# VectorE's additions of x and bias in the first MoE: four halves spread over the eight tiles of a turn

## What was changed

The additions on four token tiles (128x1024 elements each) become two halves of two token tiles. They stand at tiles 1 and 3 (x) and 6 and 7 (bias) of a turn instead of 0 and 2; the statistics move from tiles 1 to 4 to tiles 0, 2, 4 and 5. The signal `xr_sum` is given after the second half of x. The number of VectorE steps in a turn rises from 20 to 22.

```diff
-                if a == 0:
+
+                def add(rows, what):
+                    z.run(v.tensor_tensor(xn[:, ds(n * 4 + rows, 2), 0:D], xn[:, ds(n * 4 + rows, 2), 0:D], what, ALU.add))
+
+                def stat(j):
+                    z.mark(v.bn_stats(zst[:, j, :], yb[:, ds(n * 4 + j, 1), :].rearrange("p o d -> p (o d)")))
+
+                if a in (0, 2, 4):
+                    stat(a // 2)
+                elif a == 1:
                     dve.wait_ge(sem("xr_in"), n * 16 + 16)
-                    z.run(v.tensor_tensor(xn[:, ds(n * 4, 4), 0:D], xr[:, :, :], xn[:, ds(n * 4, 4), 0:D], ALU.add))
+                    add(0, xr[:, 0:2, :])
+                elif a == 3:
+                    add(2, xr[:, 2:4, :])
                     dve.sem_inc(sem("xr_sum"), 1)
-                elif a < 5:
-                    z.mark(v.bn_stats(zst[:, a - 1, :], yb[:, ds(n * 4 + (a - 1), 1), :].rearrange("p o d -> p (o d)")))
-                if a == 2:
-                    z.run(v.tensor_tensor(xn[:, ds(n * 4, 4), 0:D], xn[:, ds(n * 4, 4), 0:D], bo[:, :].unsqueeze(1).broadcast_to([P, 4, D]), ALU.add))
                 elif a == 5:
+                    stat(3)
                     z.settle()
                     dve.sem_inc(sem("dve_passed"), 1)
                     for j in range(4):
...
                     z.run(v.tensor_scalar(zvar[:, i, :], zmv[:, :, 1].unsqueeze(1), EPS, None, ALU.add))
                     dve.sem_inc(sem("z_var"), 1)
+                elif a == 6:
+                    add(0, bo[:, :].unsqueeze(1).broadcast_to([P, 2, D]))
                 elif a == 7:
                     dve.wait_ge(sem("z_rstd"), n + 1)
...
                     dve.sem_inc(sem("z_shift"), 1)
+                    add(2, bo[:, :].unsqueeze(1).broadcast_to([P, 2, D]))
...
-                z.enter(t, 20, 1)
+                z.enter(t, 22, 1)
```

## What the kernel has to compute

```python
x = L0_attn_x
xn = _layernorm(x, axis=-1)
x = x + _L0_attn_ref(xn, ...) + _L0_ffn_ref(xn, ...)
...
# in _L0_attn_ref, which gets xn as its x:
y = _layernorm(y, ln_w, ln_b)
y = _gelu(y)
y = y @ W_out.T + b_out
return x + y
...
# in _L0_ffn_ref:
g = jnp.einsum('th,ehi->tei', x, w_gate)
u = jnp.einsum('th,ehi->tei', x, w_up)
y = jnp.einsum('tei,eih->teh', _silu(g) * u, w_down)
```

## Where the time went without the edit

| what | value |
|---|---|
| median of 3 runs | 1883.06 us (1870.44 to 1893.12) |
| profiled execution | 1882.38 us |
| its span | 1880.8 us |
| PE busy | 1526.0 us (81%) |
| DVE busy | 1019.4 us (54%) |
| POOL busy | 844.0 us (45%) |
| ACT busy | 628.3 us (33%) |
| DMA | mean 118 GB/s |
| granted clock, mean | 0.893 |

### One profiled run, no edit

How to read it: one execution, slowest core, us unless ns; L and a number is a source line. 1 busy time by engine, 2 the same in 40 slices (tenths; PEclk the granted TensorE clock), 3 DMA queues, 4 the chain that set the end, 5 groups by cost and what they waited for, 6 DMA issues and landing times. The chain is left out here.

```text
span 1880.8 us, 34699 instructions
## 1 busy us (share of the span) xinstructions
PE 1526.0 (81%) x11397; PEld 1285.7 (68%) x11399; DVE 1019.4 (54%) x2541; ACT 628.3 (33%) x1445; POOL 844.0 (45%) x782
## 2 busy tenths in 40 slices
PE   6841117899999998968764598999898999989997
PEld 5730006888777776646543497989787888978896
DVE  6620004122477766756666576675657566766753
ACT  5710003113466655645443122222222222222321
POOL 2157751000366665254556444544446354445432
PEclk9975558679999999988886699999999999999999
DMA  7522220336555554453644521323222131312210
GB/s 220 193 75 105 105 78 25 93 109 193 183 174 196 183 172 147 153 172 119 207 143 143 189 97 59 101 79 93 65 89 78 62 105 60 101 54 99 83 65 34
DMA packets 168830, 221.02 MB, mean 118 GB/s; under 512 B 30308, under 2 KB 126636, under 8 KB 168704
## 3 DMA queue, kind: packets, MB, share of 16 engines
q1 hardware_dynamic: 128912, 118.62, 20.8%
q0 software_dynamic: 35680, 100.41, 15.1%
q10 hardware_dynamic: 4112, 0.26, 0.1%
HBM read 133.14 MB, written 87.84 MB: 117 GB/s over the span
## 5 line engine op out<-in xcount | busy, mean ns | idle before, releaser
L974 ACT ACTIVATE hf<-bank,b1c 128x512 f32<-128x512 f32 x256 | 176.6, 690 | 582.1 <-PE bank L1391 418.4
L1404 PE MATMUL bank<-w2h,hTh 128*128 128x256 f32 x1024 | 294.0, 287 | 1.4 <-issue 1.3
L1404 PE MATMUL bank<-w2l,hTh 128*128 128x256 f32 x1024 | 291.1, 284 | 1.0 <-issue 0.9
L1404 PE MATMUL bank<-w2h,hTl 128*128 128x256 f32 x1024 | 290.9, 284 | 0.0
L587 POOL DMA_INDIRECT expert_rows<-ey,eidx x136 | 144.1, 1060 | 276.9 <-DVE ey L1767 219.1
L680 POOL DMA_INDIRECT out_dram<-fp,idxu x128 | 130.9, 1023 | 269.6 <-DVEq L2011 232.6
L1995 DVE TENSOR_TENSOR hTl<-hf,hTh 128x512 fp32r<-128x512 f32 x256 | 235.5, 920 | 8.8
L1391 PE MATMUL bank<-fTh,w1h 128*128 128x512 f32 x512 | 209.4, 409 | 35.3 <-ACT hf L974 28.2
L672 POOL DMA_INDIRECT fp<-out_dram,idxu x128 | 136.0, 1063 | 170.3 <-DVEq L1985 82.0
L1391 PE MATMUL bank<-fTl,w1h 128*128 128x512 f32 x512 | 205.1, 401 | 0.0
L1391 PE MATMUL bank<-fTh,w1l 128*128 128x512 f32 x512 | 204.3, 399 | 0.0
(11 more groups left out here) (297 smaller groups left out, 2770.2 us busy)
## 6 DMA issues: line engine op xcount, KB each, us to landing
er<-dispatched SPq DMA_DIRECT2D x34, 518.0 KB
fr<-dispatched SPq DMA_DIRECT2D x32, 518.0 KB
th<-conv_kernels SPq DMA_DIRECT2D x32, 512.0 KB, 3.8
yl<-expert_rows SPq DMA_DIRECT2D x16, 1024.0 KB
wr<-in_L_ffn_w_dram POOLq DMA_DIRECT2D x14, 1024.0 KB
turned_rows<-xt SPq DMA_DIRECT2D x32, 256.0 KB, 2.3
xr<-in_L_attn_x_dram SPq DMA_DIRECT2D x16, 512.0 KB
out_dram<-yb SPq DMA_DIRECT2D x8, 1024.0 KB
```

What stands on the lines that cost most here:

```text
L974: nc.scalar.activation(hf[:, j % 2, :], bank[2 + j % 2][:, :], ACT.Relu, bias=b1c[:, ds(e, 1), j]).then_inc(sem("hf"), 1)
L1404: last = nc.tensor.matmul(o, x, y[r][:, j, :], start=(j == 0 and i == 0 and a % 2 == 0), stop=(j == HK - 1 and i == 2), skip_group_check=True)
```

## On the chip

Slower: a run takes 4.5% more time than it did.

| what | before | after |
|---|---|---|
| median of 10 runs | 1885.69 us (1870.44 to 1903.64) | 1970.91 us (1962.63 to 1975.21) |
| ratio, 95% interval | 1 | 1.0454 (1.0419 to 1.0488) |
| profiled execution, its span | 1882.38, 1880.8 us | 1967.61, 1966.0 us |
| PE busy | 1526.0 us (81%) | 1551.3 us (79%) |
| DVE busy | 1019.4 us (54%) | 1028.8 us (52%) |

The changed kernel is 85.2 us slower. The direction was as forecast; the size (1936 us, at most 1955) was not.

A forecast was written before the change was run, and what follows sets the result against it. It took TensorE to bound the kernel in the first MoE's expert loop; 15 turns at 18.3 instead of 14.4 us cost 58 us, against 5 to 11 us given back. It predicted 1936 us, range 1906 to 1955.

The forecast's parts named there:

- one turn under the late signal: First MoE's expert loop: with er's load held up behind xr, one period is 18.3 us instead of 14.4.
- Issue to transposes: SyncE's loads to TensorE: er lands 6.3 us after xr is issued, then 0.2 us to the transposes.
- Transposes to the next issue of xr: Rest of the turn: about 10.5 us to tile 3's eh, 1.1 for copy and half addition, 0.2 to the issue.
- The 10.5 us to tile 3's eh: From TensorE's transposes at 569.30 to the eh of the next tile 3, less the removed delays: about 10.5 us.
- The 1.3 us from tile 3's eh to the issue of xr: VectorE's copy and half addition after tile 3's eh, 1.1 us, then 0.2 us to SyncE's issue of xr.
- The forecast's own sum: Expert loop: fifteen turns load this way, 3.9 us each, 58 us, perhaps less where the pair lands quicker.
- The gain of 5 to 11 us from halves: Expert loop: halves of about 0.65 us remove most eh delays, 0.3 to 0.7 us a turn, 5 to 11 in all.
- The busy time that the forecast started from: TensorE in the first MoE's expert loop: busy 98.19 of 100 us at full clock, 14.4 us a turn.
- The other side: er's late load still lands in time or within slack, leaving only removed delays: about 1873 us; within 1% given 0.09.
- its slack of 1 us: Before the change, er lands about 1 us before TensorE transposes from it at 569.30.
- the shift: Signal xr_sum moves from tile 0 to the second half in tile 3, about 566.4, 4.6 us later.

## Looking back

### Why the forecast had the direction right and the size wrong

**The main cause** of the 85 us is the signal `xr_sum`, which the change gives in tile 3 instead of tile 0. SyncE issues its loads in program order, and the next turn's er stands behind xr, which waits for the signal. So er lands after TensorE wants it, in each of 15 turns. With the signal alone moved in the old kernel the time rose by 3.68%; with the changed VectorE code and er issued ahead of xr it was back at 1.0004 of the time before. The forecast reasoned this way, and this part held. In the changed kernel TensorE waited for er 2.8 to 4.8 us in each of these turns, 55.9 us in all; in the kernel before it waited for er only twice, 2.1 us in all, both times ahead of 500 us.

The size was missed. The forecast added up one turn under the late signal to 18.3 us; it measured 20.0. The terms are these.

**Issue to transposes:** the forecast put 6.3 us from the issue of xr to the landing of er and 0.2 to the transposes; the mean of 14 turns is 6.83. Off by 0.3 us.

**Transposes to the next issue of xr:** this is the term that failed. The forecast put 10.5 us to tile 3's eh, 1.1 for copy and half addition and 0.2 to the issue, 11.8 in all; the mean is 13.24 (in the turn from 559.31 to 572.76 it is 13.45). It was short in two places.

- The 10.5 us to tile 3's eh measured 11.6. The forecast took the old trace's durations, made at the clock 1.00, for a TensorE that now stood idle for 3 to 5 us in each turn, and put nothing for the clock. After a wait of 4.31 us the granted clock was 0.50, and the first two tiles took 6.1 us (559.31 to 565.44), where the two tiles at that place took 3.9 before (569.30 to 573.17). With eight matmuls that kept TensorE working through most of the wait, the clock was 1.00, the way to tile 3's eh 10.4 us and the whole way back 12.06 us, against 11.4 and 13.08 for the changed kernel on the same chip. So at the full clock the 10.5 us were right. The Trainium skill, page "TensorE: Matmul & The Clock Gate", section "HAM oscillation — how this bites in real kernels", describes a kernel in which the wait for a transfer lets the clock fall, so that every stretch of work starts at half of it. The trace agrees in nine of 15 turns: 0.50 right behind the wait, 1.00 later in the same turn. In the other six the stretch started at 0.67 to 1.00, and in five of them the clock fell to 0.50 within the next 3 us.
- The 1.3 us from tile 3's eh to the issue of xr measured 1.69 to 1.70 in every turn. The copy between them starts 0.45 us after the eh, as it waits for TensorE's matmuls by the down weight (0.16 us idle), and the half addition takes 0.68 us.

Two lines of the kernel before stand behind these readings: the transposes two tiles behind those at 569.30, and the eh of the next tile 3, 10.9 us behind them, of which the forecast took off 0.4 for delays that halves would remove:

```profile
573.17 0.43 PE L1192 MATMUL bank<-ident,er 128*128 128x128 f32 x2
...
580.20 0.29 DVE L1756 TENSOR_TENSOR eh<-bank,esg 128x128 f32<-128x128 f32 x1 [0.19 <-DVE xn L1779]
```

A turn came to 20.0 us instead of 18.3, so 5.5 us more than the old 14.5 and not 3.9; times 15 that is 83 us, where the traces have 78.6 more in the loop and 85.2 in all. The forecast's own sum, 58 us on 1883, is 1941 us; the 1936 it named lies 5 below, without a term for it.

**The gain of 5 to 11 us from halves:** no run shows it. With SyncE's order changed in both kernels, so that the next turn's er is issued ahead of xr, whole additions with their signal in tile 0 took 1.0001 and halves 1.0004 of the time before, each to about 0.35%. The traces lean to a loss: 14.36 us a turn with whole additions, 14.95 with halves. The kernel before had little to give. From 500 to 720 us, some 15 turns, TensorE waited for eh twice, 2.0 us in all:

```profile
PE bank L1209 <- DVE eh L1756: 2.0, 2, 1.3
```

The busy time that the forecast started from, 98.19 of 100 us, leaves 0.26 us idle in a turn of 14.4 us, as far as modelled durations can tell, and halves were to save 0.3 to 0.7 us. And the forecast never laid the new turn out to its end. In tile 7, zshift and a half addition of 0.69 us stand just ahead of the loop's start and tile 0's index steps; with er issued first TensorE waited 12 times for the eh behind them from 500 to 720 us, 6.2 us in all, and nowhere else for eh. Evenly spread counts were not evenly spread slack. The kernel with only the signal moved was quicker than the change, 1.0368 against 1.0454. That is no measure of the halves alone, as its signal follows tile 3's eh by 0.4 us and not by 1.7.

**The other side,** that er's load lands within its slack of 1 us, did not happen: the shift was several times the slack. The forecast put it at 4.6 us; with its own 1.1 us for copy and half addition it would be 5.1 (565.73 + 1.1 - 561.70). The period does not hang on it.

What stays open: how much of the 85 us the clock costs. In the traces it is about 1.0 us of a turn, 15 us in all. The one trace of the kernel with the eight matmuls has 21.9 us less between the first load of er and the last transposes than the changed kernel's on that chip. But the timed runs took 1.0440 of the time before with the matmuls and 1.0416 without them, the same within the intervals; by the medians of all executions, 1922.90 and 1934.33 us, the matmuls are 11.4 us ahead. There is no trace of the kernel before from that chip that could show its share of the loop. Why the way from issue to transposes varied between 6.1 and 7.7 us from turn to turn was not tested either.

### What to carry to other kernels

Before a step with a signal is moved, follow the signal, not only the work: list what stands behind the wait in the waiting engine's program order, and compare the shift with the slack of each. Here VectorE's halves of 0.68 us mattered less than a load of another tile that stood behind them in SyncE's stream; putting the load that nothing holds up first removes the coupling. And a forecast that opens a wait of some microseconds on TensorE should not cost the work behind it at the full clock.

### What the runs showed of the hardware

After 4.31 us of waiting TensorE's granted clock was 0.50, and four records of matmuls took 1.93 us that take 1.03 at 1.00. After waits of 3.76 and 3.28 us it was 1.00 for the first microsecond of work and 0.50 in the third, so a look at the start of the work alone would miss the fall. At 1.00 one transpose of 128x128 is recorded with 0.27 us, two in a row with 0.38 and sixteen with 1.91: the first costs 0.27 us, each further one 0.11. The Trainium skill, page "DMA: Bandwidth & Descriptors", section "Issuing engines are not separate DMA queues", says that transfers of all engines run on the same 16 DMA engines and interleave. No run here tests that, as the three loads were all issued by SyncE; that they, issued within 3 us, came as one heap, busy from about 575 to 580 us, fits it.
